# Two batches at a time on TensorE, compact softmax sums, and head scaling moved to GpSimd through DRAM

## The chip, the cores and the metric

The kernel runs on one core of one Trainium2 chip. The metric is the device time of one execution in microseconds (us). The kernel before takes 711.3 us, the median of three runs (711.26 to 712.57).

## The reference

Two transformer layers over x of shape (4 batches, 256 tokens, 128 wide) in float32. Each layer:

```python
h = layernorm(x, g1, b1); x = attention(h, h,   wq1, wk1, wv1, wo1, bo1) + x   # "self"
h = layernorm(x, g2, b2); x = attention(h, ctx, wq2, wk2, wv2, wo2, bo2) + x   # "cross", ctx is 96 wide
h = layernorm(x, g3, b3); a, gate = split(h @ w_up + b_up); x = (a * gelu(gate)) @ w_down + b_down + x
# attention: 16 heads of 64, softmax over 256 keys of q k^T / 8, then P V, then @ wo + bo
```

## The kernel before

All engines run programs written out by hand, with semaphores between them; nothing is scheduled by a compiler. TensorE is `pe`, VectorE `dve`, ScalarE `act`, GpSimd `pool`, SyncE `sp`.

An attention (there are four: self and cross in each of two layers) starts with the norm of each half of the tokens (`turn_norm` transposes on TensorE, `norm_full` on ScalarE, `norm_low` on VectorE), and the value projections in 16 chunks (`project_v`, `v_out`). Then it goes over 8 pairs of heads; `n` counts pairs. A pair has 4 steps, one for each batch b:

- `score_rows`: scores with queries on partitions, one pass of 4 matmuls, only so that VectorE can take row maxima from PSUM (`maxima`, L927). The contraction is 64 long, so two heads run side by side in the two row halves of the array.
- `score_keys` (L492): scores with keys on partitions in three split products of 4, also in row halves, into the PSUM tile `score_t` (two banks, used by every step).
- `shift` (L503): 4 matmuls over the whole array that subtract the row maxima in place. ScalarE then takes the exponential of all 1024 columns (`exponentials`, L757) into `probs_t`, which has two buffers.
- `project_qk` (L418 to L420): one 512-column projection of a coming pair (q or k of one half), whole array; ScalarE writes its high part (`qk_high`, L748) and VectorE the rest (`qk_low`, L920).
- `weigh`, for the step before: the key sums that GpSimd has added up (`add_keys`, L361) times a block of ones, which gives the softmax sum on all 64 partitions of a head (L516, into the PSUM bank `sum`), and probabilities times values (L526, into the bank `pv`). Both use the two column halves of the array. VectorE inverts the sum (`invert`, L932, 256 columns) and multiplies (`heads_out`, L937) into `heads_t`.

The weights of the projections are split into high and low parts by GpSimd (`split_q`, `split_k`). SyncE copies the values of a pair and half into `v_pair` (`copy_values`). After the last pair `last_units` multiplies `heads_t` by wo (`project_out`, L624), tile by tile, with the last `weigh` and the next `turn_norm` in between. Each float32 matmul stands in the records as two passes; the float32r ones as one.

In `first_pair` the first steps are mixed with the value chunks of the second half: `score_rows`, `score_keys` and `shift` of batch 0 stand between the second `turn_norm` and the first chunk that needs its result. PSUM is full: score 2 banks, score_t 2, pv, sum, proj0, proj1.

Of the kernel before, what the change touches and what calls it, by code (L numbers as in the profile page):

```python
# [5 lines left out]
F32 = mybir.dt.float32  # L6
# [6 lines left out]
P = 128  # L13
# [9 lines left out]
def transformer_kernel(nc, x, ctx, wq, wk_self, wv_self, wk_cross, wv_cross, wo, w_up, w_down,  # L23
# [31 lines left out]
    with ExitStack() as stack:  # L55
# [45 lines left out]
        ones = sb("ones", [P, head_dim])  # L101
        neg_max = sb("neg_max", [P, 2, 2 * seq_tiles], F32R)
        probs_t = sb("probs_t", [P, 2, 2, seq_tiles, seq])
        key_sum = sb("key_sum", [P, 2, 2, seq])
        inv_sum = sb("inv_sum", [P, 2, seq])
# [3 lines left out]
        gate = probs_t[:].rearrange("p u h k q -> p (u h) (k q)")  # L109
        credits = sb("credits", [P, 3])  # L110
# [4 lines left out]
        score_t = stack.enter_context(nc.psum_tensor("score_t", [P, 1024], F32))  # L115
        score_bank = [score[:, 0:512], score[:, 512:1024]]
        score_t_bank = [score_t[:, 0:512], score_t[:, 512:1024]]
        pv_bank = [bank("pv")[:], bank("sum")[:]]
        proj_bank = [bank("proj0")[:], bank("proj1")[:]]
        up_bank = score_t_bank + proj_bank  # L120
# [25 lines left out]
        heads_out_done = sem("heads_out_done")  # L146
# [15 lines left out]
        Q0, K0, Q1, K1 = range(4)  # L162
# [47 lines left out]
        def v_bank(j):  # L210

            if j < v_chunks // 2:
                return (score_t_bank + [pv_bank[1]])[j % 3]
            return pv_bank[j % 2]
# [9 lines left out]
        def _(sp):  # L224
# [24 lines left out]
            def copy_values(L, kind):  # L249
# [9 lines left out]

                first = pair_n(L, kind, 0) * batches + 1  # L260
                sp.wait_ge(*v_out_by(n, v_chunks // 2 - 1))
                copy_half(0, 0, first)
                sp.wait_ge(*v_out_by(n, v_chunks - 1))
                sp.wait_ge(*v_out_by(n, v_chunks - 2))
                copy_half(0, 1, first)
                with sp.Fori(1, pairs) as i:

                    done = pair_n(L, kind, i) * batches + 1
                    copy_half(i, 0, done - batches // 2)
                    copy_half(i, 1, done)  # L270

            with sp.Fori(0, layers) as L:
# [8 lines left out]
                copy_values(L, "self")  # L281
                load_attention(L, "cross")
                copy_values(L, "cross")
# [12 lines left out]
        def _(pool):  # L296

            for k, credit in enumerate((wv_split, pair_split, w_up_split)):
                pool.memset(credits[:, k:k + 1], 0.0).then_inc(credit, 1)
# [4 lines left out]
            pool.memset(ones[:], 1.0)  # L304
# [15 lines left out]
            def split_q(L, kind, i):  # L320
                link = L * links_layer + (ATT[kind] * links_att + 2) + i * 2

                pool.wait_ge(qk_made, proj_n(pair_n(L, kind, i), 0))
                pool.sem_inc(pool_held, 1)
                at = bass.ds(i * P, P)
                pool.tensor_copy(wp_hi[:, 0, :], wq_raw[:, at]).then_inc(pool_link, 1)
                pool.wait_ge(pool_link, link + 1)
                pool.sem_inc(pool_held, 1)
                pool.tensor_tensor(wp_lo[:, 0, :], wq_raw[:, at], wp_hi[:, 0, :].bitcast(F32),
                                   ALU.subtract).then_inc(pair_split, 1)  # L330

            def split_k(L, kind, i):
                k_rows = P if kind == "self" else ctx_width
                link = L * links_layer + (ATT[kind] * links_att + 2) + i * 2

                pool.wait_ge(qk_made, proj_n(pair_n(L, kind, i), 1))
                pool.sem_inc(pool_held, 1)
                at = bass.ds(i * P, P)
                pool.tensor_copy(wp_hi[0:k_rows, 1, :], wk_raw[0:k_rows, at]).then_inc(pool_link, 1)
                pool.wait_ge(pool_link, link + 2)  # L340
                pool.sem_inc(pool_held, 1)
                pool.tensor_tensor(wp_lo[0:k_rows, 1, :], wk_raw[0:k_rows, at],
                                   wp_hi[0:k_rows, 1, :].bitcast(F32), ALU.subtract).then_inc(pair_split, 1)
# [10 lines left out]
            def add_keys(n, b, first):  # L354
# [3 lines left out]
                if not (first and b < 2):  # L358
                    pool.wait_ge(sum_made, g - 1)
                p = probs_t[:, b % 2]  # L360
                pool.tensor_tensor(key_sum[:, b % 2], p[:, :, 0, :], p[:, :, 1, :],  # L361
                                   ALU.add).then_inc(key_summed, 1)

            def pair_body(L, kind, i, first, has_next):
                n = pair_n(L, kind, i)
                if has_next:
                    split_q(L, kind, i + 1)
                add_keys(n, 0, first)
                if has_next:
                    split_k(L, kind, i + 1)  # L370
                for b in range(1, batches):
                    add_keys(n, b, first)

            def attention(L, kind):
# [11 lines left out]
                split_q(L, kind, 0)  # L386
                split_k(L, kind, 0)
                for c in range(halves):
                    add_row(L, kind, c)
                pair_body(L, kind, 0, True, True)  # L390
                with pool.Fori(1, pairs - 1) as i:
                    pair_body(L, kind, i, False, True)
                pair_body(L, kind, pairs - 1, False, False)
# [21 lines left out]
        def _(pe):  # L415
# [6 lines left out]
            def turn_norm(L, kind, c):  # L422

                pe.wait_ge(ln_link, ln_n(L, kind, c) * LN_LINKS + LN_LINKS)
                for j, t in enumerate(half_tiles(c)):
                    last = nc.tensor.transpose(pv_bank[c][:, j * P:(j + 1) * P], xn[:, t, :], ident[:])
                last.then_inc(ln_turned, 1)

            def project_v(L, kind, chunks):
                k_rows, s_hi, s_lo = (P, h_hi, h_lo) if kind == "self" else (ctx_width, ctx_hi, ctx_lo)  # L430
                n = att_n(L, kind)
                for j in chunks:
# [4 lines left out]
                    if 3 <= j < v_chunks // 2:  # L437
                        pe.wait_ge(*v_out_by(n, j - 3))
                    elif j >= v_chunks // 2 + 2:
# [670 lines left out]
```

## Time and profile before

| | us |
|---|---|
| median of three runs | 711.3 |
| the profiled execution, its own time | 711.61 |
| its span, first to last instruction | 709.8 |
| PE busy (share of the span) | 674.9 (95%) |
| DVE busy | 585.0 (82%) |
| ACT busy | 266.2 (37%) |
| POOL busy | 261.8 (37%) |
| mean granted TensorE clock | 0.985 |

Busy time is an average over the whole run, and matmuls are pipelined with modelled ends, so the start-to-start distances of the timeline tell more of PE than its busy share. What released an engine from a wait stands behind "<-".

### The profile page before, as it was taken

The numbers are of one execution on the slowest core, as the hardware profiler recorded it, in microseconds if no ns is written. First come the engines' busy times: TensorE is split into PE (matmuls) and PEld (weight loads), VectorE is DVE, ScalarE is ACT, GpSimd is POOL, SyncE is SP. The second block draws the span as 40 slices with busy tenths as digits, with TensorE's granted clock in tenths as the row PEclk, the third lists the DMA queues.
The fourth block names the chain that finished last, engine by engine and source line by source line (L and its number), as shares of the span: only waits on it lengthen the run. The fifth ranks groups of instructions, "written<-read, shape, count | busy, mean of one in ns | idle before, by whom it ended". The sixth has DMA issues, their size and how long they took to land.

```text
span 709.8 us, 15768 instructions
## 1 busy us (share of the span) xinstructions
PE 674.9 (95%) x5473; PEld 496.2 (70%) x5473; DVE 585.0 (82%) x874; ACT 266.2 (37%) x363; POOL 261.8 (37%) x344
## 2 busy tenths in 40 slices
PE   5999999999999999998779999999999999999986
PEld 4666676779667676777666676767786666667876
DVE  6599999976699999967636999999677999999654
ACT  3533334323443434323334434343153434343133
POOL 5333434351243444343512434443412343433331
PEclk9999999999999999999789999999999999999998
DMA  7011111131111111131001111111210111111001
GB/s 238 16 46 30 30 43 31 30 90 31 30 31 38 37 30 30 33 103 59 1 18 30 30 39 36 30 30 33 87 46 18 43 30 30 30 44 30 2 1 30
DMA packets 44310, 28.58 MB, mean 40 GB/s; under 512 B 2608, under 2 KB 42544, under 8 KB 44272
## 3 DMA queue, kind: packets, MB, share of 16 engines
q1 hardware_dynamic: 43008, 27.27, 12.8%
q10 hardware_dynamic: 1184, 0.41, 0.2%
q8 instruction: 24, 0.39, 0.2%
q0 software_dynamic: 80, 0.39, 0.2%
q14 instruction: 14, 0.11, 0.1%
HBM read 10.76 MB, written 0.52 MB: 16 GB/s over the span
## 4 chain that ended last, share of the span: by engine, by line
PE 88%; DVE 8%; issue 3%; DMA 0%; ACT 0%; DVEq 0%; ACTq 0%
PE pv L526 16%; PE score_t L492 13%; PE score_t L503 12%; PE sum L516 11%; PE score L475 8%; PE score L624 6%; PE proj L418 4%; PE proj L419 4%; PE proj L420 4%; PE pv L683 2%; PE sum L683 2%; DVE newton L870 1%; DVE rstd L873 1%; PE score_t L418 1%; PE score_t L420 1%
## 5 line engine op out<-in xcount | busy, mean ns | idle before, releaser
L361 POOL TENSOR_TENSOR key_sum<-probs_t 128x512 f32<-128x512 f32 x128 | 163.1, 1274 | 289.1 <-ACT probs_t L757 289.0
L932 DVE RECIPROCAL inv_sum<-sum 128x256 f32<-128x256 f32 x128 | 224.9, 1757 | 33.7 <-PE sum L516 33.2
L757 ACT ACTIVATE probs_t<-score_t 128x1024 f32<-128x1024 f32 x128 | 131.1, 1024 | 299.4 <-PE score_t L503 299.4
L927 DVE TENSOR_REDUCE neg_max<-score 128x4 fp32r<-128x1024 f32 x128 | 155.7, 1217 | 8.5 <-PE score L475 7.6
L526 PE MATMUL pv<-probs_t,v_pair 128*64 128x256 f32 x1024 | 132.4, 379 | 0.0
L526 PEld LDWEIGHTS pv<-probs_t,v_pair 128*64 128x64 f32 x1024 | 73.5, 137 | 37.4 <-issue 1.2
L503 PE MATMUL score_t<-ident_r,neg_max 128*128 128x256 f32 x512 | 94.6, 307 | 2.1 <-DVE neg_max L927 2.1
L516 PE MATMUL sum<-key_sum,ones 128*64 128x256 f32 x512 | 83.5, 404 | 0.0
L503 PEld LDWEIGHTS score_t<-ident_r,neg_max 128*128 128x128 f32 x512 | 68.1, 187 | 19.6 <-DVE neg_max L927 2.9
L492 PE MATMUL score_t<-q_hi,k_lo 64*128 64x256 f32 x512 | 73.6, 284 | 0.0
L492 PE MATMUL score_t<-q_lo,k_hi 64*128 64x256 f32 x512 | 72.0, 278 | 0.0
L492 PE MATMUL score_t<-q_hi,k_hi 64*128 64x256 f32 x512 | 71.9, 277 | 0.0
L475 PEld LDWEIGHTS score<-k_hi,q_hi 64*128 64x128 f32 x512 | 38.1, 184 | 47.3 <-issue 45.2
L475 PE MATMUL score<-k_hi,q_hi 64*128 64x256 f32 x512 | 64.6, 330 | 0.0
L624 PEld LDWEIGHTS score<-wo_sb,heads_t 128*128 128x128 f32 x512 | 58.1, 192 | 3.1 <-issue 3.1
L624 PE MATMUL score<-wo_sb,heads_t 128*128 128x128 f32 x512 | 59.9, 277 | 0.0
L516 PEld LDWEIGHTS sum<-key_sum,ones 128*64 128x64 f32 x512 | 25.4, 134 | 43.1 <-issue 41.6
L937 DVE TENSOR_TENSOR heads_t<-pv,inv_sum 128x256 f32 (+1 forms) x128 | 52.8, 413 | 1.7
L492 PEld LDWEIGHTS score_t<-q_hi,k_lo 64*128 64x128 f32 x512 | 48.1, 185 | 3.0 <-ACT probs_t L757 1.5
L492 PEld LDWEIGHTS score_t<-q_lo,k_hi 64*128 64x128 f32 x512 | 48.7, 187 | 0.0
L492 PEld LDWEIGHTS score_t<-q_hi,k_hi 64*128 64x128 f32 x512 | 48.4, 186 | 0.0
L920 DVE SCALAR_TENSOR_TENSOR q_lo<-proj,q_hi 128x512 fp32r<-128x512 f32 x64 | 40.7, 635 | 9.3 <-ACT q_hi L748 9.3
(130 smaller groups left out, 859.0 us busy)
## 6 DMA issues: line engine op xcount, KB each, us to landing
v_pair<-v_sb SPq DMA_DIRECT2D x64, 256.0 KB, 2.7
wq_raw<-in_wq_dram SPq DMA_DIRECT2D x4, 512.0 KB, 4.8
wo_sb<-in_wo_dram SPq DMA_DIRECT2D x4, 512.0 KB, 3.6
wv_raw<-in_wv_self_dram SPq DMA_DIRECT2D x2, 512.0 KB, 5.7
wk_raw<-in_wk_self_dram SPq DMA_DIRECT2D x2, 512.0 KB, 7.6
w_up_raw<-in_w_up_dram SPq DMA_DIRECT2D x2, 512.0 KB, 7.9
wv_raw<-in_wv_cross_dram SPq DMA_DIRECT2D x2, 384.0 KB, 3.8
wk_raw<-in_wk_cross_dram SPq DMA_DIRECT2D x2, 384.0 KB, 5.3
```

Source lines behind the costliest of these rows:

```text
L361: pool.tensor_tensor(key_sum[:, b % 2], p[:, :, 0, :], p[:, :, 1, :], ALU.add).then_inc(key_summed, 1)
L475: m = nc.tensor.matmul(score_bank[hh][:, s * seq:(s + 1) * seq], qk_hi[0][heads_of(hh), qs], qk_hi[1][heads_of(hh), keys], start=True, sto ...
L492: nc.tensor.matmul(score_t_bank[hh][:, kt * seq:(kt + 1) * seq], k[heads_of(hh), keys], q[heads_of(hh), qs], start=(kt == 0 and part == 0) ...
L503: m = nc.tensor.matmul(to[:, :, s * P:(s + 1) * P], neg_max[:, b % 2, j:j + 1].broadcast_to([P, P]), ident_r[:, None, :].broadcast_to([P, ...
L516: m = nc.tensor.matmul(pv_bank[1][heads_of(hh), 0:seq], ones[:], key_sum[:, b % 2, hh, :], start=True, stop=True)
L526: m = nc.tensor.matmul(pv_bank[0][heads_of(hh), 0:seq], v_pair[:, b * seq_tiles + kt, heads_of(hh)], probs_t[:, b % 2, hh, kt, :], start=( ...
L624: m = nc.tensor.matmul(score_bank[c][:, j * P:(j + 1) * P], heads_t[:, i, t * P:(t + 1) * P], wo_sb[:, i, :], start=(i == 0), stop=(i == p ...
L757: nc.scalar.activation(probs_t[:, b % 2].rearrange("p h k q -> p (h k q)"), score_t[:], ACT.Exp).then_inc(exped, 1)
L920: nc.vector.scalar_tensor_tensor(out=qk_lo[which][:, half_cols(c)], in0=proj_bank[which], scalar=(scale, 1.0)[which], in1=qk_hi[which][:, ...
L927: nc.vector.tensor_reduce(neg_max[:, b % 2, :], score[:].rearrange("p (u k) -> p u k", k=seq), AX.X, ALU.max, negate=True).then_inc(maxed, 1)
L932: nc.vector.reciprocal(inv_sum[:, b % 2, :], pv_bank[1][:, 0:seq]).then_inc(inverted, 1)
L937: nc.vector.tensor_tensor(heads_t[:, bass.ds(i, 1), b * seq:(b + 1) * seq].rearrange("p a b -> p (a b)"), pv_bank[0][:, 0:seq], inv_sum[:, ...
```

## The change

A "visit" c (0 or 1) of a pair now handles the two batches 2c and 2c+1 together. On TensorE a visit runs: `score_rows` of a coming batch, `score_keys` of both batches, `score_rows` of the next coming batch, two projections (k, then q) of the next pair, `shift` of both batches, and `weigh` of both batches of the visit before. `score_t` has four banks. Projections go to the banks `proj` (q) and `pv` (k); the sums go to `score_bank[0]`, after the maxima have been read from it. `probs_t`, `key_sum` and `neg_max` have a buffer for each batch.

The sum of a (batch, head, 128 queries) is now made on 16 partitions instead of being repeated on 64: eight matmuls of 128 columns a visit, with a stationary operand of 32 columns that picks the rows, in four column groups. VectorE inverts one 128x128 block a visit. SyncE stores it to DRAM (`inv_bounce`), waits, and loads it back spread over 64 partitions a head (`inv_wide`, two DMAs). ScalarE copies `pv` unscaled to `heads_t`; GpSimd multiplies `heads_t` in place by `inv_wide` (`scale_heads`). `project_out` goes by pair instead of by token tile, and waits for the scaled heads of the last pair only where it comes to it.

At the start of an attention nothing of the scores but one `score_rows` stands between the second `turn_norm` and the chunks that need it; all value chunks are copied before the first visit. The norms transpose into the `score` banks.

The diff, cut to its core:

```diff
-        score_t = ... psum_tensor("score_t", [P, 1024], F32)
+        score_t = ... psum_tensor("score_t", [P, 2048], F32)
+        qk_bank = [proj_bank, pv_bank]
+        down_bank = [pv_bank, score_bank[1]]
...
+            def scale_by(n, c, first=False):
+                v = visit_n(n, c)
+                sp.wait_ge(inverted, v + 1)
+                sp.wait_ge(inv_loaded, v * 32 + 1)
+                sp.dma_start(inv_bounce, inv_rows[:]).then_inc(inv_stored, 16)
+                sp.wait_ge(inv_stored, (v + 1) * 16 + 1)
+                sp.wait_ge(heads_scaled, v + 1 if first else v)
+                by_head = inv_bounce.rearrange("(h k x) q -> h k x q", h=2, x=16)
+                for hh in range(2):
+                    sp.dma_start(inv_wide[hh * head_dim:(hh + 1) * head_dim, c],
+                                 by_head[hh, :, 0].partition_broadcast(head_dim)).then_inc(inv_loaded, 16)
...
+            def scale_heads(n, i, c):
+                pool.wait_ge(heads_out_done, v + 1)
+                pool.wait_ge(inv_loaded, (v + 1) * 32 + 1)
+                pool.tensor_tensor(heads, heads, inv_wide[:, c]..., ALU.mult).then_inc(heads_scaled, 1)
...
+            def weigh(n, c, scored_after=True, projected_before=True, to=score_bank[0]):
+                pe.wait_ge(key_summed, step_n(n, 2 * c + 2))
+                pe.wait_ge(maxed, step_n(n, 2 * c + 6 if scored_after else batches))
+                for r in range(2):
+                    for j in range(4):
+                        hh, s = j // seq_tiles, j % seq_tiles
+                        m = nc.tensor.matmul(to[32 * j:32 * (j + 1), 0:P], pick[:, r, :],
+                                             key_sum[:, 2 * c + r, hh, s * P:(s + 1) * P], ...)
+                m.then_inc(sum_made, 1)
+                ... # probabilities times values, both batches, as before but 512 columns of the bank
...
+            def visit(kind, n, c, first=False):
+                score_visit(n, c, (n, 2) if c == 0 else (n + 1, 0), first)
+                project_visit(kind, n, c, first)
+                shift_visit(n, c)
+                if not (first and c == 0):
+                    pe.wait_ge(qk_lo_out, proj_n(n + 1, 2 * c) + 1)
+                    weigh(*((n, 0) if c == 1 else (n - 1, 1)))
...
                 turn_norm(L, kind, 1)
                 pe.wait_ge(h_full_ready, ln_n(L, kind, 1) + 1)
+                score_rows(first, 0, True)
                 if kind == "self":
                     pe.wait_ge(h_ready, ln_n(L, kind, 1) + 1)
                 project_v(L, kind, range(half_v, half_v + 4))
...
+                weigh(last, 0, False, False)
+                pe.wait_ge(inverted, visit_n(last, 0) + 1)
+                pe.wait_ge(heads_scaled, visit_n(last, 0) + 1)
+                project_out(L, kind, 0, (0, 1))
+                weigh(last, 1, False, False, score_bank[1])
+                project_out(L, kind, 0, range(2, pairs))
+                pe.wait_ge(inverted, visit_n(last, 1) + 1)
+                project_out(L, kind, 1, range(0, pairs - 1))
+                turn_norm(L, then, 0)
+                project_out(L, kind, 1, (pairs - 1,))
...
-                nc.vector.reciprocal(inv_sum[:, b % 2, :], pv_bank[1][:, 0:seq])
-                nc.vector.tensor_tensor(heads_t[...], pv_bank[0][:, 0:seq], inv_sum[:, b % 2, :], ALU.mult)
+                nc.vector.reciprocal(inv_rows[:], bank_from[:, 0:P])
+                nc.scalar.activation(heads_t[...half_cols(c)], pv_bank, ACT.Copy)   # on ScalarE
```

VectorE's order in a visit is: the two `maxima` of the coming batches, `qk_low` of k, `qk_low` of q, `invert`; before the first visit it is `maxima` of batch 0, and only then `norm_low` of the second half. ScalarE's is: two `qk_high`, two `exponentials`, the copy of `pv`. GpSimd's over a pair is: `add_keys` 0 and 1, `scale_heads` of the pair before (half 0), `add_keys` 2, the weight split of pair i + 2, `add_keys` 3, `scale_heads` (half 1). In SyncE's loop each `scale_by` is followed by the copy of the next half of `v_pair`.

## Rows read from the trace of the kernel before

**Rows 1.** page, part 4: the chain that ended last, by engine.

```profile
PE 88%; DVE 8%; issue 3%; DMA 0%; ACT 0%; DVEq 0%; ACTq 0%
```

**Rows 2.** by line: shapes, count, busy us, mean ns, idle before, releaser.

```profile
L932 DVE RECIPROCAL inv_sum<-sum 128x256 f32<-128x256 f32 x128 | 224.9, 1757 | 33.7 <-PE sum L516 33.2
L361 POOL TENSOR_TENSOR key_sum<-probs_t 128x512 f32<-128x512 f32 x128 | 163.1, 1274 | 289.1 <-ACT probs_t L757 289.0
L927 DVE TENSOR_REDUCE neg_max<-score 128x4 fp32r<-128x1024 f32 x128 | 155.7, 1217 | 8.5 <-PE score L475 7.6 <-issue 0.4
...
L757 ACT ACTIVATE probs_t<-score_t 128x1024 f32<-128x1024 f32 x128 | 131.1, 1024 | 299.4 <-PE score_t L503 299.4
...
L937 DVE TENSOR_TENSOR heads_t<-pv,inv_sum 128x256 f32 (+1 forms) x128 | 52.8, 413 | 1.7
...
L920 DVE SCALAR_TENSOR_TENSOR k_lo<-proj,k_hi 128x512 fp32r<-128x512 f32 x64 | 40.7, 635 | 0.0
...
L748 ACT ACTIVATE k_hi<-proj 128x512 fp32r<-128x512 f32 x64 | 37.9, 592 | 0.7
```

**Rows 3.** order of time, one step: start us, length us, engine, instruction.

```profile
104.16 0.50 PE L475 MATMUL score<-k_hi,q_hi 64*128 64x256 f32 x4
...
104.50 0.28 PE L492 MATMUL score_t<-q_hi,k_lo 64*128 64x256 f32 x2
...
105.30 0.74 PE L503 MATMUL score_t<-ident_r,neg_max 128*128 128x256 f32 x4
...
105.88 0.39 PE L418 MATMUL proj<-h_hi,wp_lo 128*128 128x512 f32 x1
...
106.11 0.40 PE L419 MATMUL proj<-h_lo,wp_hi 128*128 128x512 f32 x1
...
106.67 0.65 PE L516 MATMUL sum<-key_sum,ones 128*64 128x256 f32 x4
...
107.15 1.03 PE L526 MATMUL pv<-probs_t,v_pair 128*64 128x256 f32 x8
...
107.37 1.76 DVE L932 RECIPROCAL inv_sum<-sum 128x256 f32<-128x256 f32 x1 [0.20 <-PE sum L516]
...
108.12 0.51 PE L475 MATMUL score<-k_hi,q_hi 64*128 64x256 f32 x4
```

**Rows 4.** stretches: length, PE, PEld, DVE, ACT, POOL busy, clock, DMA.

```profile
36.84:143.76 106.92, 106.92 (x948) 74.10 (x946) 101.58 (x109) 40.82 (x54) 42.31 (x51) 1.00 0.11 33
...
334.60:341.00 6.40, 5.61 (x34) 5.41 (x35) 1.99 (x3) 1.45 (x2) 1.69 (x4) 0.73 0.01 3
```

**Rows 5.** order of time, first attention, after its first half of projections.

```profile
20.99 0.60 PE L426 MATMUL sum<-ident,xn 128*128 128x128 f32 x4
...
22.06 1.23 DVE L927 TENSOR_REDUCE neg_max<-score 128x4 fp32r<-128x1024 f32 x1 [0.91 <-PE score L475]
...
22.42 0.76 ACT L731 ACTIVATE h_full<-sum,cols 128x512 f32<-128x512 f32 x1
...
23.22 0.69 DVE L896 TENSOR_TENSOR h_lo<-h_full,h_hi 128x512 fp32r<-128x512 f32 x1
```

**Rows 6.** order of time, end of the first self-attention.

```profile
153.45 3.84 PE L624 MATMUL score<-wo_sb,heads_t 128*128 128x128 f32 x32
...
162.54 0.69 DVE L905 TENSOR_TENSOR x_sb<-score,x_sb 128x512 f32<-128x512 f32 x1 [2.33 <-PE score L624]
...
168.06 0.66 PE L426 MATMUL pv<-ident,xn 128*128 128x128 f32 x4 [0.19 <-DVE xn L882]
```

**Rows 7.** page, part 6: DMA issues, KB each, median us to landing.

```profile
v_pair<-v_sb SPq DMA_DIRECT2D x64, 256.0 KB, 2.7
...
wo_sb<-in_wo_dram SPq DMA_DIRECT2D x4, 512.0 KB, 3.6
```

**Rows 8.** order of time, first MLP, between its two halves.

```profile
334.63 0.66 PE L426 MATMUL sum<-ident,xn 128*128 128x128 f32 x4 [1.65 <-DVE xn L882]
...
336.04 5.44 PE L683 MATMUL pv<-w_down_sb,heads_t 128*128 128x128 f32 x32 [0.75 <-DVE heads_t L1020]
```

More of the change, by code:

```diff
@@ new lines, in score_visit @@
+            def score_visit(n, c, after, first=False):
+                if after is not None:
+                    if not first:
+                        pe.wait_ge(inverted, visit_n(n, c) - 1)
+                    score_rows(*after)
+                pe.wait_ge(qk_lo_out, proj_n(n, 2 * c + 2))
+                if not (first and c == 0):
+                    pe.wait_ge(exped, step_n(n, 2 * c))
+                for b in (2 * c, 2 * c + 1):
+                    score_keys(n, b)
+                if after is not None:
+                    score_rows(after[0], after[1] + 1)
@@ new lines, in attention @@
+            def attention(L, kind):
+                n = att_n(L, kind)
+                first = pair_n(L, kind, 0)
+                half_v = v_chunks // 2
+                then = "cross" if kind == "self" else "mlp"
+                if kind == "self":
+                    pe.wait_ge(h_ready, ln_n(L, kind, 0) + 1)
+                project_v(L, kind, range(0, half_v - 2))
+                pe.wait_ge(h_ready, ln_n(L, kind, 0) + 1)
+                project_qk(kind, first, K0, False)
+                project_qk(kind, first, Q0, False)
+                project_v(L, kind, range(half_v - 2, half_v))
+                turn_norm(L, kind, 1)
@@ L645, in attention @@
+                visit(kind, first, 0, True)
+                visit(kind, first, 1, True)
                 pe.sem_inc(pe_held, 1)
                 with pe.Fori(1, pairs - 1) as i:
-                    pair_body(L, kind, i, True)
-                pair_body(L, kind, pairs - 1, False)
-                last_units(L, kind, "cross" if kind == "self" else "mlp")
+                    for c in range(halves):
+                        visit(kind, pair_n(L, kind, i), c)
+                last = pair_n(L, kind, pairs - 1)
@@ L775, in attention, with visit @@
+            def visit(n, i, c, first, projects, weighed=True):
+                b = 2 * c
+                if projects:
+                    qk_high(n + 1, 2 * c)
+                    qk_high(n + 1, 2 * c + 1)
+                exponentials(n, b, first)
+                exponentials(n, b + 1, first)
+                if weighed:
+                    heads_out(*((n, i, 0) if c == 1 else (n - 1, i - 1, 1)))
             def attention(L, kind):
@@ L943, in first_pair, with visit, attention @@
+            def visit(n, c, projects, weighed=True, scores=True):
+                if scores:
+                    for b in (2 - 2 * c, 3 - 2 * c):
+                        maxima(n + c, b)
+                if projects:
+                    qk_low(n + 1, 2 * c)
+                if projects:
+                    qk_low(n + 1, 2 * c + 1)
+                if weighed:
+                    invert(*((n, 0) if c == 1 else (n - 1, 1)))
+            def attention(L, kind):
                 n = pair_n(L, kind, 0)
```

479 lines of the change are left out of this document (191 added, 288 removed).

## Prediction

> **What bounds the kernel now.** I read the chain that ended last first: TensorE holds 88% of it, VectorE 8% [rows 1]. The chain says who is late, not why, so next comes the order of time in the attention loop, where most of the span lies. One step of one batch takes 3.96 us (108.12 - 104.16) [rows 3], and in the stretch of 27 such steps PE is busy for all 106.92 us [rows 4]. It waits for nobody there. VectorE is busy for 101.58 us of it [rows 4] and idles 0.20 us a step, before the reciprocal [rows 3]: it is almost the second bound. Taking 1757 ns of reciprocal and 413 ns of multiply [rows 2] from it is therefore worth nothing by itself; it only permits PE to go faster. What PE's own stream becomes is the question.
>
> **PE's step, taken apart.** The stages last: score_rows 0.34, score_keys 0.80, shift 0.58, projection 0.79, sum 0.48, values 0.97 [rows 3]. Two 512-column products start 0.23 apart [rows 3], so 256 columns take 0.115. Then pure streaming is: score_rows 0.23 (4 matmuls, two side by side), score_keys 0.69 (12, side by side), shift 0.46 (4, alone), projection 0.69. The values are 8 float32 passes, side by side, in 0.97 less a change: I take 0.21 a pair, 0.85, and 0.43 for the sum's 4 passes. Together 3.35. The other 0.61 are three changes of how the array is cut: row halves to whole array 0.23, whole to column halves 0.15, column halves to row halves 0.23 (in each the ends of two neighbouring stages are longer than their matmuls).
>
> **The visit (two batches).** Row work 2 x (0.23 + 0.69) = 1.84; projections 1.38; shifts 0.92; values 1.70: 5.84, as before. Changes: 0.23 + 0.15 + 0.23 once a visit, where two steps had 1.22. New is a cut into four column groups and from there to two; no row shows it. It costs at least 0 (if it is no change) and at most the 0.23 of the dearest one; I take 0.15, as for the entry to column halves, the nearest. The sum is 16 passes (eight matmuls) of 128 columns, each 0.107 long (half of 0.21). If four groups run at once this is 0.43; if they go no faster than the fastest matmul pace in the trace, 12 in 0.69 or 0.058 each, it is 0.93. The values run two groups without loss, so I lean to the low end: 0.53. Before it was 0.86 for two batches.
>
> One wait is added: the second score_rows of a visit needs the maxima of the first. A result is seen 0.2 us after its stage ends (reciprocal at 107.37, values from 107.15) [rows 3], and the maxima take 1.22 [rows 2]: ready 0.34 + 0.2 + 1.22 = 1.76 after the visit begins, while the keys of both batches end at 0.34 + 1.38 = 1.72; with a weight load no longer hidden, 0.17 lost. VectorE must not be behind, and isn't: 2 x 1.22 + 2 x 0.63 + half a reciprocal, 0.88, are 4.6 a visit. ScalarE has 2 x 1.02 + 2 x 0.59 + a copy like 0.59 = 3.8; GpSimd 2 x 1.27, a product of the same size 1.27, and the split. Before the sum PE also waits for k's low part: k is ready at 3.0, high part to 3.8, low part to 4.6 after the visit begins, and the shifts end at 4.7. That fits by 0.1. Queued behind this wait are both sums and values, and behind those everything.
>
> V = 5.84 + 0.61 + 0.15 + 0.53 + 0.17 = 7.30, against 2 x 3.96 = 7.92.
>
> **The DRAM trip** is off the path in the loop. From the inverse on: store 2.7, load 2.7 (a copy of the same 512-byte pieces) [rows 7], plus about 0.6 to issue the second load behind the first: 6.0 a visit on SyncE, below 7.3. With the 3.6 of a DRAM load twice as large [rows 7] for both it is 7.8. The copy of v_pair queued behind it is needed a visit later. GpSimd comes to the product in the following visit, some 9 us after the inverse.
>
> **What is lost at the start.** Times from the second turn_norm (20.99 [rows 5]). h_full is there at 2.2, h_lo at 2.9 [rows 5]; in between PE had a whole score step. Now score_rows starts at 2.25, its maxima run from 2.8 to 4.0, and only then does VectorE make h_lo, until 4.7. Four value chunks (0.69 each) and two projections bring PE to 9.0, score_rows of batch 1 with its changes to 9.7, four chunks to 12.4. Copies of the last chunks, behind the maxima of batch 1 on VectorE, end at 13.2. The first visit starts at 13.3. It has no weigh and takes 4.9. The second one's keys wait until both exponentials of the first are done (ready at 6.6 of its time): 1.2 more than V. Then 12 visits, one without projections (V - 1.38), and 2.7 to the last shift S: 13.3 + 4.9 + V + 1.2 + 12V + V - 1.4 + 2.7 = 14V + 20.7 = 122.9. In cross attention the chunks don't need h_lo, so it is 2.0 less.
>
> **And at the end.** The last but one weigh ends at S + 2.5. project_out now needs heads_scaled of pair 6, half 1. GpSimd gets the last exponential, adds two key sums (1.27 each) from S + 0.8 on, and scales (1.27): S + 4.7. So PE idles 2.2. Two pairs of wo take 1.8 (128-column float32 passes at 0.11 each; 32 fill most of 3.84 [rows 6]), the last weigh 2.5, six pairs 5.3, seven 6.2, with changes S + 20.9. The residual and norm beside it take 5.5 (162.54 to 168.06 [rows 6]) and are ready by then. The last half's DRAM trip ends at S + 16, before its use.
>
> Self: the next turn_norm is at 122.9 + 20.9 = 143.8, against 168.06 - 20.99 = 147.1 [rows 5, 6]: 3.3 less, and 0.7 more behind it, as half as much of wo is left. Cross: 3.3 + 2.0 = 5.3, of which the MLP, waiting for the norm, keeps 5.2. Two layers: 2 x (4.0 + 5.2) = 18.4.
>
> **The clock.** After an idle 1.65 us and one of 0.75 around a few transposes, the granted clock was 0.73 in the stretch [rows 4, 8], so between its two levels of 2.4 and 1.2 GHz, and 32 passes took 5.44 [rows 8] where they had taken 3.84 [rows 6]: 1.6 lost. The new start of self attention has the same shape (idle 1.6, one score_rows, idle 2.1), the new end idles 2.2. I charge 1.5 at four of these eight places, 6 in all; the ends are 0 and 12. The MLP itself changes nothing: its new wait for the fourth gate lies before a transpose that already waits for VectorE [rows 8].
>
> **Sum.** 711.6 (profiled execution, 0.3 above the median) - 18.4 + 6 = 699.2; forecast 699.0, 1.7% faster.
>
> **The skill.** No row shows four groups at once. The Trainium skill, TensorE: Matmul & The Clock Gate, "Measured speedup vs the span model", has four row tiles at 3.07 times one; 16 passes at 0.107 over 3.07 would be 0.56 by that estimate, against 0.53 here: + 2 us in all, 701.
>
> **Rivals.**
> - The compact sum is bound by the pace of matmuls, not by their columns. Short matmuls make this possible: the trace never has one start faster than every 0.058. Sum 0.93 instead of 0.53 in 64 weighs: + 26, 725. It decides from 0.72 on (0.19 x 64 = 12.2 eats the gain). For: never was there a stationary operand this narrow or a cut in four. Against: 0.058 is what columns alone explain. Chance 0.17. The same page of the Trainium skill, "Wait — 56ns, not 53.3ns?", gives 62 ns for each matmul where the sequencer decodes it, which would be this rival; 0.058 is already below it.
> - Four groups run at full rate and cost no change of their own: - 0.25 x 64 = 16, 683; without clock loss 677. Chance 0.10.
> - The DRAM trip sets the period: 7.8 instead of 7.3, 64 times, 731. It decides where store plus loads exceed V. Speaks against it that 2.7 is the nearest row. Chance 0.06.
> - The losses at start and end are larger (clock down at all eight places, k's low part late in each visit by 0.1): 699 + 6 + 6 = 711, no change to be seen. Chance 0.12.
> - The forecast, 690 to 708: 0.55.
>
> **Range and chances.** A difference under 0.2% (1.4 us) can't be told from none here. Faster: 0.55 + 0.10 and a third of the fourth case, 0.69; same 0.07; slower 0.24. The range takes in the bounds of the sum: 682 to 726: it leaves out the DRAM case, the far end of the second rival, and little else.
>
> **What would show it.** Right: visits 7.1 to 7.5 apart with PE never idle over 0.2 us; VectorE idle for a third of the loop; the sum's stage, entry included, 0.5 to 0.8; first visit some 13 us after turn_norm; about 2 us of PE idle before project_out, ended by GpSimd's product. Wrong: a stage of 1.0 or more for the 16 passes; waits of PE for q_lo, for inv_rows or of GpSimd for the DMA inside the loop; a granted clock below 1.00 in the loop.

## The result, and the profile of the changed kernel

The changed kernel takes 878.2 us (median of four runs, 872.6 to 882.4) against 711.3 us (711.0 to 712.6): ratio 1.234, 95% interval 1.226 to 1.242, slower. The profiled execution took 882.4 us with a span of 880.6, at a mean granted clock of 0.900.

Page of the changed kernel, part 4 (the chain that ended last, by engine and by line) and part 6 (DMA issues, KB each, median us to landing):

```profile
DMA 68%; PE 17%; SPq 4%; DVE 3%; issue 3%; ACT 2%; POOL 1%; DVEq 0%; POOLq 0%; ACTq 0%
DMA inv_wide<-inv_bounce 54%; DMA inv_bounce<-inv_rows 12%; SPq L267 4%; PE score_t L451 3%; PE score_t L452 3%; PE score_t L453 3%; DMA wv_raw<-in_wv_cross_dram 2%; PE score_t L520 1%; PE score L505 1%; PE pv L698 1%; PE score L698 1%; ACT probs_t L772 1%; PE score_t L532 1%; PE pv L451 1%; POOL w_up_lo L341 1%
...
v_pair<-v_sb SPq DMA_DIRECT2D x64, 256.0 KB, 7.2
inv_wide<-inv_bounce SPq DMA_DIRECT2D x128, 128.0 KB, 7.0
inv_bounce<-inv_rows SPq DMA_DIRECT2D x64, 64.0 KB, 1.5
```

TensorE's 88% of the chain [rows 1] has become 17%, and 66% is the trip of the inverses through DRAM. The copy of `v_pair`, the same instruction as before, lands in 7.2 us instead of 2.7 [rows 7].

The waits of the changed kernel, all engines (us in total, times, longest), and below them SyncE's own queue:

```profile
POOL heads_t L388 <- DMA inv_wide<-inv_bounce: 356.3, 64, 10.0
...
DVE inv_rows L949 <- DMA inv_bounce<-inv_rows: 167.1, 48, 10.1
...
PE pv L557 <- DMA v_pair<-v_sb: 101.9, 47, 5.0
...
PE score L604 <- POOL heads_t L388: 35.2, 8, 8.6
```

```profile
SPq L262 <- DMA inv_wide<-inv_bounce: 323.7, 60, 7.5
```

GpSimd waits for the load in every one of the 64 visits. SyncE may not store the next block before the last load has read the buffer, VectorE may not overwrite `inv_rows` before the store has read it, and TensorE waits for `v_pair`, whose copy stands behind the load. The order of time in the loop (start us, length us, engine, instruction, idle before) answers to [rows 3]:

```profile
128.49 0.64 PE L545 MATMUL score<-key_sum,pick 128*32 128x128 f32 x16
...
130.63 0.33 SPq L262 DMA_DIRECT2D inv_bounce<-inv_rows  x1
...
130.87 1.27 POOL L388 TENSOR_TENSOR heads_t<-heads_t,inv_wide 128x512 f32 x1 [4.15 <-DMA inv_wide<-inv_bounce]
...
131.42 3.41 PE L557 MATMUL pv<-probs_t,v_pair 128*64 128x256 f32 x16 [2.29 <-DMA v_pair<-v_sb]
...
132.18 1.24 SPq L267 DMA_DIRECT2D inv_wide<-inv_bounce  x2
...
132.19 0.96 DVE L949 RECIPROCAL inv_rows<-score 128x128 f32<-128x128 f32 x1 [3.23 <-DMA inv_bounce<-inv_rows]
...
133.91 0.65 SPq L278 DMA_DIRECT2D v_pair<-v_sb  x1
...
140.48 0.33 SPq L262 DMA_DIRECT2D inv_bounce<-inv_rows  x1
```

The circle can be read off: store issued at 130.63, its data in DRAM and the loads issued at 132.18, loads landed and the next store issued at 140.48. That is 1.55 + 8.30 = 9.85 us a visit, where TensorE alone would need 7.3. The idle TensorE also loses its clock. Stretches of the same trace (length, busy time of PE, PEld, DVE, ACT, POOL, then the granted clock, DMA share, GB/s) answer to [rows 4], where it was 1.00:

```profile
130.63:132.20 1.57, 0.78 (x6) 0.53 (x8) 0.01 (x1) 0.00 (x0) 1.33 (x2) 0.85 0.25 72
132.20:133.90 1.70, 1.70 (x12) 0.97 (x10) 0.94 (x1) 0.00 (x0) 1.70 (x2) 0.50 0.03 9
```

The values of this visit run at the lower of the two levels (0.50, that is 1.2 GHz) and take 3.41 us; the next visit's take 1.95. While a load runs the DMA engines move little. This is the DMA view of 133.5 to 141.5 us, in 40 slices of 0.2 us (first line: share busy, in tenths; second line: GB/s):

```profile
DMA  1111211212010311224551221013557676551008
GB/s 36 44 46 44 44 38 41 49 41 46 20 15 15 59 44 23 44 46 51 36 44 41 56 44 33 26 51 79 123 156 192 187 220 210 177 151 51 0 3 238
```

Some 44 GB/s for five microseconds, with engines shown as mostly idle, and 200 GB/s as soon as the copy of `v_pair` has its turn.

### The profile page after: what moved, and what is told of

Read it like the earlier page. It is cut to its first block, busy times and chain, and to the rows that moved or that the text cites. A ratio compares the mean times of both kernels' runs of the same rounds, so it can differ in the third digit from the quotient of the medians.

```text
span 880.6 us, 17219 instructions
## 1 busy us (share of the span) xinstructions
PE 690.6 (78%) x5985; PEld 534.3 (61%) x5985; DVE 406.9 (46%) x682; ACT 304.9 (35%) x427; POOL 339.8 (39%) x413
## 4 chain that ended last, share of the span: by engine, by line
DMA 68%; PE 17%; SPq 4%; DVE 3%; issue 3%; ACT 2%; POOL 1%; DVEq 0%; POOLq 0%; ACTq 0%
DMA inv_wide<-inv_bounce 54%; DMA inv_bounce<-inv_rows 12%; SPq L267 4%; PE score_t L451 3%; PE score_t L452 3%; PE score_t L453 3%; DMA wv_raw<-in_wv_cross_dram 2%; PE score_t L520 1%; PE score L505 1%; PE pv L698 1%; PE score L698 1%; ACT probs_t L772 1%; PE score_t L532 1%; PE pv L451 1%; POOL w_up_lo L341 1%
## 5 line engine op out<-in xcount | busy, mean ns | idle before, releaser
L557 PE MATMUL pv<-probs_t,v_pair 128*64 128x256 f32 x1024 | 152.4, 449 | 101.9 <-DMA v_pair<-v_sb 101.9
L388 POOL TENSOR_TENSOR heads_t<-heads_t,inv_wide 128x512 f32 (+1 forms) x64 | 81.1, 1268 | 356.3 <-DMA inv_wide<-inv_bounce 356.3
L949 DVE RECIPROCAL inv_rows<-score 128x128 f32<-128x128 f32 x64 | 61.3, 958 | 225.2 <-DMA inv_bounce<-inv_rows 167.1
L772 ACT ACTIVATE probs_t<-score_t 128x1024 f32<-128x1024 f32 x128 | 123.9, 1022 | 16.3 <-PE score_t L532 16.3
L778 ACT ACTIVATE heads_t<-pv 128x512 f32 (+1 forms) x64 | 38.3, 599 | 253.3 <-PE pv L557 253.3
L604 PE MATMUL score<-wo_sb,heads_t 128*128 128x128 f32 x512 | 68.0, 298 | 35.2 <-POOL heads_t L388 35.2
L604 PEld LDWEIGHTS score<-wo_sb,heads_t 128*128 128x128 f32 x512 | 65.4, 211 | 40.5 <-issue 33.5
L764 ACT ACTIVATE k_hi<-pv 128x512 fp32r<-128x512 f32 x64 | 38.3, 598 | 146.0 <-PE pv L453 145.3
L532 PE MATMUL score_t<-ident_r,neg_max 128*128 128x256 f32 x512 | 70.9, 280 | 0.0
L935 DVE SCALAR_TENSOR_TENSOR k_lo<-pv,k_hi 128x512 fp32r<-128x512 f32 x64 | 44.3, 692 | 35.3 <-ACT k_hi L764 35.3
```

The costliest lines, as they stand in the source:

```text
L388: pool.tensor_tensor(heads, heads, inv_wide[:, c].rearrange("p (s r) q -> p r s q", r=2), ALU.mult).then_inc(heads_scaled, 1)
L532: m = nc.tensor.matmul(to[:, :, s * P:(s + 1) * P], neg_max[:, b, j:j + 1].broadcast_to([P, P]), ident_r[:, None, :].broadcast_to([P, seq_ ...
L557: m = nc.tensor.matmul(pv_bank[heads_of(hh), r * seq:(r + 1) * seq], v_pair[:, b * seq_tiles + kt, heads_of(hh)], probs_t[:, b, hh, kt, :] ...
L604: m = nc.tensor.matmul(score_bank[c][:, j * P:(j + 1) * P], heads_t[:, i, t * P:(t + 1) * P], wo_sb[:, i, :], start=(i == 0 and j == 0), s ...
L764: nc.scalar.activation(qk_hi[which][:, half_cols(c)], qk_bank[which], ACT.Copy, scale=(scale, 1.0)[which]).then_inc(qk_hi_out, 1)
L772: nc.scalar.activation(probs_t[:, b].rearrange("p h k q -> p (h k q)"), score_t[:, (b % 2) * 1024:(b % 2 + 1) * 1024], ACT.Exp).then_inc(e ...
```

## The experiments

Theory at the start: the load spreads eight rows of 512 bytes over 128 partitions, the 64 partitions of a head read the same four rows, and something in that makes it slow; everything else of the change is as predicted. The rival: two buffers would be enough, since it is the circle of store and load that is too long; and, beside it, that the new TensorE stream is itself slower than thought.

**Without the trip.** All stores and loads of the inverse are gone, and GpSimd multiplies by a constant 1; the softmax stays unnormalized.

```diff
-                scale_by(...)                                 # all four calls on SyncE
-                dve.wait_ge(inv_stored, v * 16 + 1)
-                pool.wait_ge(inv_loaded, (v + 1) * 32 + 1)
+                pool.wait_ge(inverted, v + 1)
```

> The changed kernel without the trip through DRAM: SyncE neither stores nor loads the inverse, VectorE doesn't wait for the store, and GpSimd multiplies the heads by a constant 1.0 as soon as the inverse of that visit is there. So the softmax isn't normalized here; every other instruction and wait stays. Theory (the trip sets the period, now 9.85 us a visit): TensorE's own 7.3 us a visit comes back, 682 to 715 us in all, nearest 699 as in my sum. Rival (the visit itself is longer than I worked out, by waits of TensorE for ScalarE or VectorE): 730 to 800. If the trip were no cause: 878 as before.

Measured: 698.1 us (697.2 to 699.2), ratio 0.982 (0.979 to 0.984). TensorE's rows in the loop of this run (line numbers are those of each kernel, and shift by a few from one to the next):

```profile
62.70 0.64 PE L542 MATMUL score<-key_sum,pick 128*32 128x128 f32 x16
65.16 0.50 PE L502 MATMUL score<-k_hi,q_hi 64*128 64x256 f32 x4
...
72.46 0.50 PE L502 MATMUL score<-k_hi,q_hi 64*128 64x256 f32 x4
```

A visit takes 7.30 us (72.46 - 65.16), what the prediction had. So all of the 180 us between 698 and 878 is the trip. From store to store the changed kernel takes 9.93 us on average over the 60 such distances inside its four attentions, so 60 x 2.6 are 158; TensorE's waits for the scaled heads at the ends of the attentions are 35.2 us instead of 8.6, another 27. Together that is 5 more than the 180: without the trip the second visit of each of the four attentions has a wait of its own of 1.2 us (below), so its 7.3 is not the whole of that run's visits.

**Loads from distinct places.** The same pieces, sizes and order, but the source is wq, a different place for every partition and piece; the heads are multiplied by weights.

```diff
-                                 by_head[hh, :, 0].partition_broadcast(head_dim)).then_inc(inv_loaded, 16)
+                                 wq[0, hh * head_dim:(hh + 1) * head_dim].rearrange("p (k x q) -> p k x q", x=2, q=P)[:, :, 0]
+                                 ).then_inc(inv_loaded, 16)
```

> Only the source of the two loads is changed: the same 64 partitions of four 512-byte pieces each, but every piece comes from its own place in DRAM (rows of a weight array) instead of 64 partitions reading the same four. The heads are so multiplied by weights and not by the inverse of their sum. All waits and the store stay. Theory A (many reads of the same few rows of DRAM are slow): landing falls from 7.0 us to 2.5 to 3.6, the time to 700 to 730 us. Theory B (512-byte pieces out of DRAM are slow wherever they lie, or the order store, wait, load is): landing stays near 7, time near 878.

Measured: 706.4 us (702.5 to 707.8), ratio 0.992 (0.988 to 0.995); the load lands in 2.9 us, `v_pair` in 2.8. Number and size of the pieces and the store ahead of them are not enough to make the load slow; where the pieces come from decides. (Here the four pieces of a partition lie 1024 bytes apart and the rows of neighbouring partitions 4096, and within a load nothing is read twice.)

**A compact buffer.** Only the eight rows that are read are stored (4 KB), side by side, and each partition gets one piece of 2048 bytes. Here, and in all runs below, nothing is left out.

```diff
-        inv_bounce = nc.dram_tensor("inv_bounce", [P, P], F32).ap()
+        inv_bounce = nc.dram_tensor("inv_bounce", [2 * 4, P], F32).ap()
...
-                sp.dma_start(inv_bounce, inv_rows[:]).then_inc(inv_stored, 16)
+                sp.dma_start(inv_bounce, inv_rows[0:P:16, :]).then_inc(inv_stored, 16)
...
+                by_head = inv_bounce.rearrange("(h k) q -> h (k q)", h=2)
...
-                    sp.dma_start(inv_wide[hh * head_dim:(hh + 1) * head_dim, c],
-                                 by_head[hh, :, 0].partition_broadcast(head_dim)).then_inc(inv_loaded, 16)
+                    sp.dma_start(inv_wide[hh * head_dim:(hh + 1) * head_dim, c].rearrange("p k q -> p (k q)"),
+                                 by_head[hh].partition_broadcast(head_dim)).then_inc(inv_loaded, 16)
```

> Nothing is left out of the computation. The store takes only the 8 different rows of the inverse (4 KB in place of 64 KB), one behind the other in DRAM, so each load reads one 2048-byte piece for a partition instead of four of 512: 64 pieces a DMA in place of 256. If the slow load is paid per piece: landing 2.5 to 3.5 us, time 700 to 730 us. If it is paid per byte read from the same place: landing still 6 to 8 us, time 860 to 890.

Measured: 707.5 us (704.4 to 708.2), ratio 0.993 (0.990 to 0.996); the load lands in 2.9 us. With four statements changed (the buffer, the store, its view and the load) the change is a small gain of 0.7%. But 64 partitions read the same bytes here too, so "same places" alone is not the cause.

**Two buffers.** Two DRAM buffers of the changed kernel's layout, with a load semaphore each, so that a store needn't wait for the load before it.

```diff
-        inv_bounce = nc.dram_tensor("inv_bounce", [P, P], F32).ap()
+        inv_bounce = nc.dram_tensor("inv_bounce", [2, P, P], F32).ap()
...
-                sp.wait_ge(inv_loaded, v * 32 + 1)
-                sp.dma_start(inv_bounce, inv_rows[:]).then_inc(inv_stored, 16)
+                sp.wait_ge(inv_loaded[c], visit_n(n, c) * 16 + (1 - 16 * c))
+                sp.dma_start(inv_bounce[c], inv_rows[:]).then_inc(inv_stored, 16)
```

> Nothing is left out of the computation. Two DRAM buffers and two load semaphores, one for each half, so that the store of a visit no longer waits for the load of the visit before. If the chain of store, wait and load, one behind the other, is what costs: the loads overlap and the time falls to 700 to 760 us. If the loads themselves fill the queue (about 6.8 us for the 256 KB of a visit, and the copy of v_pair of some 1.9 us behind them in the same queue): at most 0.7 us a visit is won, 830 to 878 us.

Measured: 839.9 us (839.8 to 840.0), ratio 1.181 (1.178 to 1.184). That is 38 us less than the changed kernel, 0.6 a visit, as the second expectation had it, and still far above the kernel before. The load still lands in 6.8 us and the store behind it in 6.4: a second buffer gives back little where the transfers themselves fill the time.

**What makes the load slow.** Two things were still mixed: many small reads of the same row, and the distance of the rows, 16 x 512 = 8192 bytes in the changed kernel. The next run pads each row by 32 bytes and is otherwise the changed kernel; the one after it keeps the compact buffer, but with a gap, so that small pieces remain; and four more set the distance of eight stored rows.

```diff
 # pitch 544 bytes, eight rows read 8704 apart
-        inv_bounce = nc.dram_tensor("inv_bounce", [P, P], F32).ap()
+        inv_bounce = nc.dram_tensor("inv_bounce", [P, P + 8], F32).ap()[:, 0:P]
 # compact rows with a gap: W = P + 8, and for the last four 2048, 1024, 512, 256
-        inv_bounce = nc.dram_tensor("inv_bounce", [2 * 4, P], F32).ap()
+        inv_bounce = nc.dram_tensor("inv_bounce", [2 * 4, W], F32).ap()[:, 0:P]
```

> The changed kernel with one number different: the rows of the DRAM buffer are 544 bytes long (512 used), so that the eight rows which are read back lie 8704 bytes apart instead of 8192. Nothing of the computation is left out. Theory 'distance' (reads at a power of two of bytes from one another meet in one part of the memory): the load lands in about 2.9 us as in the runs with distinct rows and with the compact buffer, and the time is 700 to 715 us. Theory 'many small reads of one row' (512 descriptors of 512 bytes, 64 of them on each row, are slow wherever the rows lie): the load still lands in about 7 us and the time is 870 to 885 us.

> The compact buffer of eight rows, but with a gap of 32 bytes between them, so that a partition receives four pieces of 512 bytes and not one of 2048. All eight rows lie within 4.4 KB. Nothing of the computation is left out. Theory 'distance': there is no large distance any more, so the load lands in about 2.9 us and the time is 704 to 712 us. Theory 'many small reads of one row': the load lands in 6 to 7 us although everything is close together, and the time is 840 to 880 us. If it lies between (about 4 to 5 us), both the size of a piece and the distance have a share.

> As the run with adjacent rows of 544 bytes (only eight rows of 512 bytes are stored, four pieces a partition are loaded), with the rows 8192 bytes apart as in the changed kernel. Nothing of the computation is left out. Theory 'distance': the load lands in about 7 us again and the time is 865 to 885 us, though only 4 KB are stored. Rival, the 60 KB of copies that the changed kernel also stores have a part in it: the load lands in less than 6 us and the time is below 840 us.

> The same with the rows 4096 bytes apart. Nothing of the computation is left out. If every power of two of at least some KB puts the rows in one part of the memory, as slow as 8192 (load 7 us, 865 to 885 us); if the place is chosen by the address at a grain of a few KB, half as bad (load 3.5 to 5 us, 710 to 790 us).

> The same with the rows 2048 bytes apart. Nothing of the computation is left out. By a grain of a few KB: load about 3 to 3.5 us, 703 to 715 us. If any power of two is bad: load 7 us, 865 to 885 us.

> The same with the rows 1024 bytes apart. Nothing of the computation is left out. Both theories but 'any power of two' give a load of about 2.9 us and 703 to 709 us.

Measured, in order of the distance between the rows that are read (landing times are medians; times of the last four runs are of one execution each, in which the kernel before took 712.3):

| distance, bytes | pieces a partition | load lands, us | `v_pair` lands, us | time, us |
|---|---|---|---|---|
| 512, compact | 1 of 2048 | 2.9 | 2.8 | 707.5 |
| 544 | 4 of 512 | 3.2 | 3.0 | 705.4, ratio 0.992 (0.989 to 0.994) |
| 1024 | 4 of 512 | 3.0 | 2.9 | 703.4 |
| 2048 | 4 of 512 | 3.2 | 3.0 | 710.7 |
| 4096 | 4 of 512 | 4.3 | 4.2 | 721.0 |
| 8192 | 4 of 512 | 6.7 | 7.2 | 875.0 |
| 8192, the changed kernel | 4 of 512 | 7.0 | 7.2 | 878.2 |
| 8704, the changed kernel padded | 4 of 512 | 3.1 | 2.9 | 706.3, ratio 0.993 (0.991 to 0.995) |

The rows of the page's part 6 for the two runs that decide, the padded one first, then the one that stores 4 KB in rows 8192 bytes apart:

```profile
v_pair<-v_sb SPq DMA_DIRECT2D x64, 256.0 KB, 2.9
inv_wide<-inv_bounce SPq DMA_DIRECT2D x128, 128.0 KB, 3.1
inv_bounce<-inv_rows SPq DMA_DIRECT2D x64, 64.0 KB, 1.6
```

```profile
v_pair<-v_sb SPq DMA_DIRECT2D x64, 256.0 KB, 7.2
inv_wide<-inv_bounce SPq DMA_DIRECT2D x128, 128.0 KB, 6.7
```

Two rows of the table stand out. At 8704 bytes, farther apart than at 8192, with the same pieces, the same repeated reads and the same 64 KB store, the load is fast: a padding of 32 bytes a row takes 172 us off the kernel. And with only 4 KB stored, 8192 bytes are as slow as before. So the distance decides, with everything else kept; small pieces and their repetition alone do not make the load slow, and the amount stored has no part in it. Whether 8192 bytes would be slow as well with pieces of another size, or with rows that are each read only once, no run here shows. From 2048 to 8192 bytes the landing time grows with the distance; below 2048 there is no trend. This is the DMA view of the run with 4096, from 124.2 to 128.6 us, in slices of 0.11 us:

```profile
DMA  0000000000000223333232222344455545646379
GB/s 0 0 0 0 0 0 0 0 0 0 0 0 23 84 84 98 88 93 89 84 93 79 65 84 93 93 84 88 75 93 93 88 70 74 98 70 107 79 200 284
```

A level of some 88 GB/s, twice the 44 at 8192 bytes. Halving the distance doubles the rate, as if reads at such a distance shared one part of the memory, which serves so much and no more. That last clause is argued; the runs show the distances and the rates, not which parts there are, nor whether 16 KB would be worse. Of the rivals, "many small reads of one row" fell with the padded run and again with the one of 544 bytes, and "any power of two" with 1024, 2048 and 4096. The times expected under the theory that was left held in all six runs (705.4 to 710.7 us for 544, 2048 and 8704 bytes, 703.4 for 1024, 721.0 for 4096, 875.0 for 8192); the landing times came up to 0.3 us later or earlier than the 2.9 and 7 named.

The Trainium skill, DMA: Bandwidth & Descriptors, "Specifications", asks for transfers of at least 512 bytes for full rate. Seven of the eight cases have exactly such pieces, and they land in anything from 3.0 to 7.0 us: the rule was kept, and did not protect.

**The end of an attention.** The compact kernel is 9 us above the one without the trip. In the waits, TensorE waits for `xn` before the transposes of a norm for 12.2 us in 10 waits against 5.0 in 3. One attention's end of the compact kernel, in order of time, TensorE and then GpSimd and VectorE:

```profile
152.19 2.02 PE L604 MATMUL score<-wo_sb,heads_t 128*128 128x128 f32 x16 [2.35 <-POOL heads_t L388]
...
170.27 0.66 PE L459 MATMUL score<-ident,xn 128*128 128x128 f32 x4 [1.79 <-DVE xn L897]
```

```profile
166.34 1.28 POOL L341 TENSOR_TENSOR wv_lo<-wv_raw,wv_hi 96x512 fp32r<-96x512 f32 x1
...
166.52 1.12 DVE L885 TENSOR_TENSOR newton<-half_root,rstd 128x4 f32<-128x4 f32 x1
...
167.98 0.16 DVE L885 TENSOR_TENSOR newton<-half_root,rstd 128x4 f32<-128x4 f32 x1
```

The same 4-element instruction takes 0.16 us or 1.12, and the long one ends with GpSimd's subtraction (167.64 and 167.62). It is not a single case: in this trace 19 of VectorE's single steps of this size take more than 0.3 us, up to 1.6, and every one of them overlaps a GpSimd instruction; 16 end within 0.04 us of the end of one (the other three stand beside rows that the view merges). GpSimd came late to its last scaling, so the weight splits that it does afterwards now fall beside VectorE's chain of small steps. What share of the 9 us this is, no run separates. The next run moves a wait: the first two pairs of the output projection need only heads that were scaled a visit earlier.

```diff
-                pe.wait_ge(heads_scaled, visit_n(last, 0) + 1)
+                pe.wait_ge(heads_scaled, visit_n(last, 0) - 1)
                 project_out(L, kind, 0, (0, 1))
                 weigh(last, 1, False, False, score_bank[1])
+                pe.wait_ge(heads_scaled, visit_n(last, 0) + 1)
```

> The compact buffer, and at the attention's end the first quarter of the output projection (groups 0 and 1, which need only heads that were scaled a visit earlier) no longer waits for the scaling of the visit before the last; that wait is put behind the last weighing of the values. Nothing of the computation is left out. If the 2.15 us of idle TensorE before the output projection are on the path, four attentions give back 8 to 10 us with the clock's share: 697 to 700 us. Rival: the end of the attention is set by the last scaling through DRAM and then by VectorE and GpSimd splitting the next weights, so that TensorE waits later for the same time: 706 to 708 us.

Measured: 694.2 us (692.5 to 695.0), ratio 0.975 (0.973 to 0.977); the wait is gone:

```profile
148.06 1.95 PE L557 MATMUL pv<-probs_t,v_pair 128*64 128x256 f32 x16
149.94 2.05 PE L604 MATMUL score<-wo_sb,heads_t 128*128 128x128 f32 x16
```

The gain on the compact kernel is 13 us, more than the 8 to 10 expected, and the time lies below the 697 to 700 named. The wait was on the path, and the rival is out, though the wait for `xn` stays (13.2 us in 8).

**And the start.** In addition, VectorE makes the low part of the second norm before the first maxima.

```diff
-                maxima(n, 0)
                 norm_low(L, kind, 1)
+                maxima(n, 0)
```

> The kernel before this one in the list, and in addition VectorE makes the low part of the second half of the normalized input before it forms the maxima of the first score tiles, on which TensorE waits at the start of an attention for 1.99 us in the trace. Nothing of the computation is left out. If that wait is on the path, two self attentions (and the cross ones as far as they wait there too) give 3 to 7 us more: 692 to 697 us. Rival: the maxima then come later, the first exponentials with them, and TensorE waits for those instead: no change against the kernel before it, 697 to 700 us.

Measured: 689.7 us (685.1 to 694.1), ratio 0.972 (0.968 to 0.975), the fastest here, ahead of both kernels. The first attention's start, without and with the edit (TensorE's first rows that have a wait):

```profile
24.96 0.50 PE L505 MATMUL score<-k_hi,q_hi 64*128 64x256 f32 x4 [1.73 <-ACT h_full L748]
27.46 0.79 PE L451 MATMUL score_t<-wv_hi,h_lo 128*128 128x512 f32 x1 [1.99 <-DVE h_lo L912]
```

```profile
24.25 0.49 PE L451 MATMUL score_t<-wv_hi,h_lo 128*128 128x512 f32 x1 [0.22 <-DVE h_lo L912]
```

The wait for `h_lo` falls from 1.99 us to 0.22, and the four chunks behind it no longer start at the lower clock. From this first `score_rows` to the keys that wait for the exponentials it is 15.90 us (23.53 to 39.43) instead of 19.94 (24.96 to 44.90), so 4.0 less. The 1.4 us by which the run with the edit is ahead before that lie ahead of the edit's place and are not its work. The wait for the exponentials stays (1.23 after 1.24), so the rival is out. The 4.5 us between the medians are within the 3 to 7 expected, though the time itself is below the 692 to 697 named. But the single runs scatter (685.1 to 694.1) into those of the run before, so the gain of this last edit is less certain than the others, and the profiled execution is the fastest of the four.

## Why the prediction was wrong, by its own steps

- **TensorE's visit: right.** V = 7.30 was measured as 7.30. Of its unknown parts, the sum's stage with its entry took 0.58 (start to start, 62.70 to the values at 63.28) where I had put 0.15 + 0.53, between the bounds 0.43 and 1.16. The rival "bound by the pace of matmuls", 725 us at 0.17, is out: 16 passes in 0.58 are one in 0.036, faster than the 0.058 that was the fastest pace before. That the total agrees to 0.01 is partly luck: two projections and two shifts took 2.60 (67.41 to 70.01) where 2.30 and a change of 0.15 had been put, and the shorter sum made up for it.
- **The DRAM trip: the step that failed.** It said "store 2.7, load 2.7 (a copy of the same 512-byte pieces)", in all 6.0 a visit, with 7.8 as the upper end. Measured: store 1.5, loads 8.3, in all 9.85. The nearest rows [rows 7] were copies whose sources lie in SBUF or run through DRAM without gaps; none showed eight rows at 8 KB from each other, read 64 times over, and I took the size of the pieces for what made them alike. Both ends of the bound were prices of the same well-spaced kind, so the bound was no bound. The rival that named this case had the right circle (store plus loads above V), a chance of 0.06 and a price of 731 us; by the measured 9.85 it would have been 699 + 64 x 2.55 = 862 before the ends and the clock. Two of the signs that the prediction named for being wrong came with it: GpSimd waiting for the DMA inside the loop (64 times, 356.3 us) and a granted clock below 1.00 there.
- **Queued behind it: missed.** The copy of `v_pair` "is needed a visit later" held for a queue of 6 us. Behind a slow load it lands in 7.2, and TensorE waits 101.9 us for it.
- **The end of an attention: half right.** TensorE's idle of 2.2 before the output projection was 2.15. That the last half's trip ends before its use was true, but its way through GpSimd's order was not priced: 9 us between the run without the trip and the compact one.
- **The start: right but for the clock.** Taken from the run without the trip, where nothing else disturbs: idles of 1.73 and 1.99 (1.6 and 2.1 predicted), the exponentials' wait 1.23 (1.2). But the first visit began 15.1 us after `turn_norm` (22.25 to 37.34), not 13.3. Four value chunks right behind the two idles ran mostly at the lower clock level, 4.44 us (27.07 to 31.51) for 2.76; these 1.7 are what was charged under the clock, and without them it is 13.4. So a self attention took 145.1 from norm to norm (22.25 to 167.35), with 143.8 predicted and 147.1 before.
- **The clock: right in kind, larger in size, uneven in place.** It had charged 1.5 at four of eight places. In the run without the trip four places lost: the two starts of self attention 1.7 each, and in the first layer's cross attention both the start and the end. From their second `turn_norm` to the MLP's first the two cross attentions took 146.2 and 141.6 us (before: 146.9 both), with the same idles of 1.72, 0.87 and 1.25 at their start and 2.15 at their end. The second gained the 5.3 that the steps gave without any clock loss; the first lost 3.1 at its start (from 175.65 to the first visit 14.57 against 11.48) and 1.6 at its end. The stretches at the start, first and second layer (columns as above), and TensorE's first passes of the output projection at the end:

```profile
175.65:195.00 19.35, 16.75 (x91) 12.94 (x90) 11.30 (x15) 7.08 (x13) 3.14 (x8) 0.82 0.09 28
...
521.15:540.00 18.85, 15.00 (x107) 11.85 (x108) 12.93 (x16) 8.65 (x13) 4.97 (x10) 1.00 0.10 29
```

```profile
304.17 3.62 PE L601 MATMUL score<-wo_sb,heads_t 128*128 128x128 f32 x16 [2.15 <-POOL heads_t L385]
...
646.60 2.02 PE L601 MATMUL score<-wo_sb,heads_t 128*128 128x128 f32 x16 [2.15 <-POOL heads_t L385]
```

Together 8.1 us where 6 were charged. And "the MLP itself changes nothing" did not hold: its 32 passes, behind the same idles of 1.65 and 0.75 as before [rows 8], took 3.81 us and not 5.44:

```profile
333.77 3.81 PE L695 MATMUL pv<-w_down_sb,heads_t 128*128 128x128 f32 x32 [0.75 <-DVE heads_t L999]
```

- **The sum.** 699.2 was the time of this change with a trip that costs nothing, and such a kernel takes 698.1. So close a match is partly luck: the attentions with the norms between them gave 11.7 us where the sum had 12.4, and outside them the first 22 us lost 1.3 while the MLPs and the end gave back 4.0, for which the sum had nothing. With a padded buffer it takes 706.3. None of the steps asked how the buffer lies in DRAM, and that alone was worth 172 us.

## What to carry to other kernels

Before a DRAM buffer is read back by many partitions, look at the distance of the rows that are read: with eight rows, each read by 64 partitions, at 4096 and 8192 bytes the rate fell to 88 and 44 GB/s, and at 8192 a padding of 32 bytes a row, or storing only what is read, side by side, cured it. A transfer whose pattern no row of the trace shows has no upper bound from the nearest row, and if it stands in a circle with the loop (store, load, next store) or ahead of another copy on the same queue, that is the rival to price highest. When a wait is added at the end of a loop, ask what each consumer needs by then; here the moved wait gave back more than the whole change had gained.

## What the runs showed of the hardware that was not expected

- The distance of the rows read decides the rate of a DRAM load that spreads eight 512-byte rows over 128 partitions: it lands in 3.0 to 3.2 us up to 2048 bytes, 4.3 at 4096, 6.7 to 7.0 at 8192, 3.1 at 8704.
- While such a load is slow, the DMA engines are shown as mostly 10 to 20% busy, and what is queued behind it is late too: `v_pair` 7.2 instead of 2.8, in the run with two buffers the store 6.4 instead of 1.5.
- Float32 passes of 128 columns into four column groups, with a stationary operand of 32 columns, come 16 in 0.58 us, start to start of the stages, so with one change of cut included.
- Idles of the same length at the same places in two layers cost 3.1 + 1.6 us of clock in one and nothing in the other (granted clock over the start 0.82 and 1.00).
- A small VectorE instruction beside one of GpSimd can last until that one ends: 128x4 elements take 0.16 us, but 1.12 beside a subtraction of 1.28.
